# The mask's centre from the mean-free image, sample 0's first chunk masked in two row parts, and the instruction orders relaid

## The edit

The two ramp-weighted sums (`mr`) are taken from the image minus its group mean, which is known after `gq`, and multiplied by the reciprocal standard deviation later, in `mc`; before, they read the normalised image that `gn` writes. Two of the five small steps of `mc` become one. For sample 0's chunk 0 the mask's addition, its product, the relu and the column difference (`md`, `mx`, `relu`, `wv`) are done in two parts, rows 0 to 14 and the rest. The identity matrix is loaded after the convolution's weights, and TensorE's first matmuls wait for the group-mean matrix alone. The order lists of all engines are laid anew, for all samples.

```diff
-        means = [(group_mean[:, :], t["group_mean"]), (ident[:, :], t["ident"])]
+        means = [(group_mean[:, :], t["group_mean"])]
...
+        def rows_of(s, c, part):
+
+            return (slice(0, PART_ROW), slice(PART_ROW, HH))[part] if s == 0 and c == 0 else slice(0, HH)
+
...
+        PART_ROW = HH // 2 + 1
...
                     sp.dma_start(conv_w[:, c, :, :], t["conv_w"][:, c, :, :]).then_inc(s_conv[c], 16)
+                sp.dma_start(ident[:, :], t["ident"]).then_inc(s_ident, 16)
...
+                    if half == 1 and inner_terms == 0 and c == 0:
+                        pe.wait_ge(wino_in[0], 2)
...
+                def relu(s, c, part=0, *_):
+
+                    act.wait_ge(mask_vec, mask_at(s, c, 11 + part))
+                    v = inner(c)[:, rows_of(s, c, part), :]
+                    nc.scalar.activation(v, v, ACT.Relu).then_inc(relu_done, 1)
...
+                def wv(s, c, part=0):
+
+                    dve.wait_ge(relu_done, c + 1 + (1 if c else part))
+                    rows = (slice(0, PART_ROW + 1), slice(PART_ROW + 1, HH + 2))[part] if c == 0 else slice(0, HH + 2)
+                    nc.vector.tensor_tensor(wino_v[:, c, rows, :], pad[:, c, rows, 0:WW], pad[:, c, rows, 2:WW + 2], ALU.subtract).then_inc(wino_in[c], 1)
...
+                    dve.wait_ge(gn_act[CONV_GN][c], gn_at(CONV_GN, s, 1))
+                    by = ramp[:, :].unsqueeze(2 - a).broadcast_to([P, HH, WW])
+                    nc.vector.scalar_tensor_tensor(out=img(msk[:, :]), in0=img(x_of(s)[:, c, :]), scalar=nmean[CONV_GN][:, c:c + 1],
+                                                   in1=by, op0=ALU.add, op1=ALU.mult,
+                                                   accum_out=s1[:, c, a:a + 1]).then_inc(mask_vec, 1)
+
+                def ms(s, c):
+
                     dve.wait_ge(gn_act[CONV_GN][c], normed(CONV_GN, s))
-                    by = ramp[:, :].unsqueeze(2 - a).broadcast_to([P, HH, WW])
-                    nc.vector.scalar_tensor_tensor(out=img(msk[:, :]), in0=inner(c), scalar=1.0, in1=by, op0=ALU.mult, op1=ALU.mult,
-                                                   accum_out=s1[:, c, a:a + 1]).then_inc(mask_vec, 1)
...
-                    nc.vector.tensor_scalar(cen[:, 0, c, :], s1[:, c, :], total[:, c:c + 1], None, ALU.mult).then_inc(mask_vec, 1)
+                    nc.vector.tensor_scalar(cen[:, 0, c, :], s1[:, c, :], rstd[CONV_GN][:, c:c + 1], total[:, c:c + 1], ALU.mult, ALU.mult).then_inc(mask_vec, 1)
...
-                    nc.vector.tensor_scalar(cen[:, 1, c, :], cen[:, 2, c, :], MAGIC, None, ALU.subtract).then_inc(mask_vec, 1)
-                    dve.wait_ge(mask_vec, mask_at(s, c, 8))
-                    nc.vector.tensor_scalar(cen[:, 3, c, :], cen[:, 1, c, :], 1.0, -STEP, ALU.subtract, ALU.mult).then_inc(mask_vec, 1)
+                    nc.vector.tensor_scalar(cen[:, 3, c, :], cen[:, 2, c, :], MAGIC + 1.0, -STEP, ALU.subtract, ALU.mult).then_inc(mask_vec, 1)
...
+                def md(s, c, part=0):
...
+                def mx(s, c, part=0):
```

The head of VectorE's list (the lists of the other engines and the rest of this one are moved about in the same way):

```diff
-mr.0.0@0 mr.1.0@0 ms.0@0 mc.0@0 mb.0@0 md.0@0 mx.0@0 mr.0.1@0 wv.0@0 mr.1.1@0 ms.1@0 mc.1@0 mb.1@0 md.1@0 mx.1@0
-wv.1@0 ww.1@0 wu.0@0 ww.0@0 wu.1@0 wa.0@0 wb.0@0 wa.1@0 wa.2@0 wb.1@0 wb.2@0 kron.0@0 kron.1@0 wa.3@0 wb.3@0
+mr.0.0@0 mr.1.0@0 ms.0@0 mc.0@0 mb.0@0 md.0.0@0 md.0.1@0 mx.0.0@0 mx.0.1@0 mr.0.1@0 wv.0.0@0 mr.1.1@0 ms.1@0 mc.1@0
+wv.0.1@0 mb.1@0 md.1@0 mx.1@0 wv.1@0 ww.1@0 wu.0@0 ww.0@0 wu.1@0 kron.0@0 wa.0@0 wb.0@0 wa.1@0 wb.1@0 wa.2@0 wb.2@0
```

More of the change, by code:

```diff
@@ L119 @@
 SP_ORDER = """
[L120 to L129, removed]
+load.1@1 load.0@1 sx.0.2@0 bcw.0@0 bl.0@0 sx.1.3@0 bcw.1@0 cl.0@0 bl.1@0 cl.1@0 bcw.2@0 sx.2.2@0 sx.2.3@0 sx.2.0@0
+bl.2@0 sx.2.1@0 bl.3@0 cl.3@0 cl.2@0 bl.5@0 bl.4@0 spill@0 load.0@2 cl.4@0 load.1@2 bl.6@0 cl.5@0 sx.3.3@0 sx.3.0@0
+sx.3.1@0 sx.3.2@0 bl.7@0 bl.9@0 cl.6@0 cl.8@0 bl.8@0 cl.7@0 spill@1 bcw.0@1 bl.0@1 sx.0.2@1 cl.0@1 cl.9@0 sx.1.3@1
+bcw.1@1 bl.1@1 back@0 sx.2.2@1 cl.1@1 bcw.2@1 sx.2.1@1 bl.2@1 sx.2.0@1 sx.2.3@1 bl.3@1 cl.3@1 bl.4@1 cl.2@1 cl.4@1
+bl.6@1 cl.5@1 bl.5@1 sx.3.0@1 sx.3.2@1 sx.3.1@1 sx.3.3@1 cl.6@1 bl.7@1 spill@2 load.1@3 load.0@3 bl.8@1 bl.9@1 cl.7@1
+cl.9@1 bcw.0@2 bl.0@2 bcw.1@2 bl.1@2 bcw.2@2 cl.8@1 sx.0.2@2 sx.1.3@2 cl.1@2 cl.0@2 bl.2@2 sx.2.0@2 sx.2.3@2 sx.2.2@2
+cl.2@2 sx.2.1@2 bl.3@2 bl.5@2 bl.4@2 store.0@0 store.1@0 back@1 cl.3@2 cl.5@2 bl.6@2 cl.4@2 sx.3.1@2 sx.3.0@2 sx.3.2@2
+sx.3.3@2 cl.6@2 bl.7@2 cl.7@2 cl.8@2 bl.8@2 bl.9@2 cl.9@2 bcw.0@3 sx.0.2@3 cl.0@3 bcw.1@3 bl.0@3 bl.1@3 sx.1.3@3
+sx.2.2@3 cl.1@3 bcw.2@3 sx.2.3@3 bl.2@3 sx.2.0@3 sx.2.1@3 cl.3@3 bl.4@3 bl.3@3 cl.2@3 cl.4@3 bl.5@3 bl.7@3 cl.5@3
+bl.6@3 sx.3.0@3 sx.3.1@3 sx.3.3@3 store.0@1 sx.3.2@3 store.1@1 back@2 cl.6@3 cl.8@3 cl.7@3 bl.8@3 bl.9@3 cl.9@3
 store.0@2 store.1@2 store.0@3 store.1@3
@@ L139 @@
[L139 to L143, removed]
@@ L194 @@
-up.0.1.7@3 down.0.1.3@3 down.0.1.4@3 down.0.1.5@3 up.0.1.8@3 down.0.1.6@3 down.0.1.7@3 down.0.1.8@3
+wc.1.2@0 wc.1.3@0 wc.2.2@0 wc.2.3@0 gm1.2.0@0 wc.3.0@0 gm2.2.0@0 gm1.0.1@1 comb@0 wc.3.2@0 turn.1.0.0@0 turn.1.0.1@0
+wc.3.3@0 turn.1.0.2@0 turn.1.0.3@0 wc.3.1@0 up.1.0.0@0 up.1.0.1@0 up.1.0.2@0 gm1.2.1@0 up.1.0.3@0 up.1.0.4@0
+down.1.0.0@0 up.1.0.5@0 down.1.0.1@0 up.1.0.6@0 down.1.0.2@0 down.1.0.3@0 gm2.2.1@0 up.1.0.7@0 down.1.0.4@0 up.1.0.8@0
+down.1.0.5@0 turn.1.1.0@0 turn.1.1.1@0 down.1.0.6@0 turn.1.1.2@0 turn.1.1.3@0 down.1.0.7@0 gm1.0.0@1 up.1.1.0@0
@@ new lines @@
+up.1.1.1@0 down.1.0.8@0 gm2.0.0@1 up.1.1.2@0 up.1.1.3@0 down.1.1.0@0 up.1.1.4@0 down.1.1.1@0 down.1.1.2@0 down.1.1.3@0
+gm1.3.0@0 up.1.1.5@0 up.1.1.6@0 down.1.1.4@0 up.1.1.7@0 up.1.1.8@0 down.1.1.5@0 gm2.3.0@0 gm2.0.1@1 down.1.1.6@0
+down.1.1.7@0 down.1.1.8@0 gm1.3.1@0 gm2.3.1@0 f1@0 f2@0 f3@0 yi.0@0 v.0@0 conv.0.0@1 v.1@0 conv.0.1@1 bc.0@0
+conv.0.2@1 bc.1@0 conv.0.3@1 conv.0.4@1 v.2@0 conv.0.5@1 bc.2@0 red.0@0 red.1@0 z@0 conv.1.0@1 conv.1.1@1 conv.1.2@1
+cen.0@0 conv.1.3@1 conv.1.4@1 conv.1.5@1 gm1.2.0@1 conv.2.0@1 gm2.2.0@1 yi.1@0 var.0@0 red.2@0 turn.1.0.0@1
@@ new lines @@
+turn.1.0.1@1 red.3@0 turn.1.0.2@1 turn.1.0.3@1 conv.2.1@1 cen.1@0 up.1.0.0@1 up.1.0.1@1 up.1.0.2@1 yi.2@0 var.1@0
+up.1.0.3@1 conv.3.0@1 v.3@0 conv.3.1@1 conv.3.2@1 red.4@0 conv.2.2@1 conv.2.3@1 conv.2.4@1 conv.2.5@1 conv.3.3@1
+conv.3.4@1 conv.3.5@1 red.5@0 gm1.0.0@2 down.1.0.0@1 down.1.0.1@1 gm1.2.1@1 up.1.0.4@1 up.1.0.5@1 gm2.0.0@2 gm1.0.1@2
+gm2.2.1@1 down.1.0.2@1 down.1.0.3@1 up.1.0.6@1 red.6@0 up.1.0.7@1 turn.1.1.0@1 turn.1.1.1@1 turn.1.1.2@1 turn.1.1.3@1
+down.1.0.4@1 down.1.0.5@1 up.1.0.8@1 up.1.1.0@1 gm2.0.1@2 down.1.0.6@1 down.1.0.7@1 up.1.1.1@1 up.1.1.2@1 red.7@0
@@ new lines @@
+down.1.0.8@1 up.1.1.3@1 down.1.1.0@1 down.1.1.1@1 up.1.1.4@1 up.1.1.5@1 up.1.1.6@1 up.1.1.7@1 down.1.1.2@1
+down.1.1.3@1 cen.2@0 down.1.1.4@1 up.1.1.8@1 gm1.3.0@1 var.2@0 down.1.1.5@1 down.1.1.6@1 down.1.1.7@1 gm2.3.0@1
+down.1.1.8@1 yi.3@0 red.8@0 conv.0.0@2 conv.0.1@2 conv.0.2@2 gm1.3.1@1 gm2.3.1@1 f1@1 red.9@0 f2@1 f3@1 conv.0.3@2
+bc.0@1 bc.1@1 conv.0.4@2 v.0@1 conv.0.5@2 red.10@0 v.1@1 v.2@1 conv.1.0@2 conv.1.1@2 red.11@0 conv.1.2@2 yi.0@1
+cen.3@0 conv.1.3@2 var.3@0 red.0@1 red.1@1 bc.2@1 conv.1.4@2 cen.0@1 conv.1.5@2 conv.2.0@2 var.0@1 yi.1@1 bo.0@0
@@ new lines @@
+gm1.2.0@2 conv.2.1@2 bo.1@0 conv.2.2@2 z@1 conv.2.3@2 gm2.2.0@2 red.2@1 conv.2.4@2 turn.1.0.0@2 turn.1.0.1@2
+conv.2.5@2 turn.1.0.2@2 turn.1.0.3@2 red.3@1 up.1.0.0@2 up.1.0.1@2 up.1.0.2@2 yi.2@1 cen.1@1 conv.3.0@2 up.1.0.3@2
+conv.3.1@2 var.1@1 gm1.1.0@0 red.4@1 conv.3.2@2 conv.3.3@2 conv.3.4@2 gm1.1.1@0 conv.3.5@2 v.3@1 up.1.0.4@2 gm1.2.1@2
+down.1.0.0@2 down.1.0.1@2 down.1.0.2@2 up.1.0.5@2 up.1.0.6@2 gm2.2.1@2 down.1.0.3@2 up.1.0.7@2 up.1.0.8@2 down.1.0.4@2
+red.5@1 turn.1.1.0@2 turn.1.1.1@2 down.1.0.5@2 turn.1.1.2@2 turn.1.1.3@2 down.1.0.6@2 down.1.0.7@2 up.1.1.0@2
@@ new lines @@
+up.1.1.1@2 down.1.0.8@2 up.1.1.2@2 up.1.1.3@2 up.1.1.4@2 up.1.1.5@2 down.1.1.0@2 down.1.1.1@2 down.1.1.2@2
+down.1.1.3@2 up.1.1.6@2 gm1.3.0@2 down.1.1.4@2 up.1.1.7@2 up.1.1.8@2 down.1.1.5@2 down.1.1.6@2 gm2.3.0@2 down.1.1.7@2
+down.1.1.8@2 red.6@1 red.7@1 gm1.3.1@2 cen.2@1 gm2.3.1@2 yi.3@1 var.2@1 z@2 f1@2 red.8@1 gm2.1.1@0 gm2.1.0@0 f2@2 f3@2
+gm1.0.0@3 gm1.0.1@3 turn.0.0.0@0 turn.0.0.1@0 bc.0@2 gm2.0.0@3 turn.0.0.2@0 red.9@1 turn.0.0.3@0 turn.0.1.0@0
+up.0.0.0@0 up.0.0.1@0 bc.1@2 gm2.0.1@3 bc.2@2 turn.0.1.1@0 up.0.0.2@0 up.0.0.3@0 down.0.0.0@0 v.0@2 up.0.0.4@0
@@ new lines @@
+up.0.0.5@0 down.0.0.1@0 v.1@2 down.0.0.2@0 up.0.0.6@0 up.0.0.7@0 turn.0.1.2@0 down.0.0.3@0 down.0.0.4@0 up.0.0.8@0
+turn.0.1.3@0 down.0.0.5@0 up.0.1.0@0 up.0.1.1@0 down.0.0.6@0 up.0.1.2@0 up.0.1.3@0 down.0.0.7@0 down.0.0.8@0 red.10@1
+red.11@1 up.0.1.4@0 cen.3@1 down.0.1.0@0 down.0.1.1@0 down.0.1.2@0 up.0.1.5@0 down.0.1.3@0 v.2@2 up.0.1.6@0 up.0.1.7@0
+yi.0@2 var.3@1 up.0.1.8@0 down.0.1.4@0 down.0.1.5@0 down.0.1.6@0 down.0.1.7@0 down.0.1.8@0 red.0@2 red.1@2 conv.0.0@3
+conv.0.1@3 conv.0.2@3 cen.0@2 yi.1@2 var.0@2 conv.0.3@3 conv.0.4@3 conv.0.5@3 conv.1.0@3 red.2@2 conv.1.1@3 conv.1.2@3
@@ new lines @@
```

(85 more changed lines are left out.)

205 lines of the change are left out of this document (71 added, 134 removed).

## The program it belongs to

```python
x = x + _L0_conv_ref(_gn(x), ...)   # masked 3x3 convolution: the change is here
x = x + _L1_conv_ref(_gn(x), ...)   # upsample, leaky relu, clip, downsample
x = x + _L2_conv_ref(_gn(x), ...)   # state-space scans on three levels
x = x + _L3_conv_ref(_gn(x), ...)   # as L1

# in L0, per channel of the normalised image x (28 x 28):
sumX = jnp.maximum(x.sum((2, 3)), 1e-09)
mu_x = jnp.maximum(jnp.round((ix * x).sum((2, 3)) / sumX), 1.0)
mu_y = jnp.maximum(jnp.round((iy * x).sum((2, 3)) / sumX), 1.0)
m = jnp.abs(posX - mu_xg) + jnp.abs(posY - mu_yg)
m = jnp.maximum(1.0 - m * mask_weight, -1.0)        # 1.0 where filt is not 1
x_relu = jnp.maximum(x * m, 0.0)
out = conv3x3(x_relu, weight) + bias
```

## Where the time went without the edit

| | before |
|---|---|
| time, median of 3 | 847.93 us (845.13 to 850.09) |
| profiled execution, its time and the span of its slowest core | 851.72 us, 849.9 us |
| busy in that span: TensorE matmul, VectorE, ScalarE | 731.3, 723.4, 544.1 us (86%, 85%, 64%) |
| busy from 0 to 20 us: TensorE matmul, VectorE, ScalarE | 2.50, 8.18, 10.55 us |
| granted TensorE clock, mean of that core | 0.928 to 0.948 over the cores, 0.937 on core 0 |

### Its profile

How to read it: one execution, slowest core, us unless ns; L and a number is a source line. 1 busy time by engine, 2 the same in 40 slices (tenths; PEclk the granted TensorE clock), 3 DMA queues, 4 the chain that set the end, 5 groups by cost and what they waited for, 6 DMA issues and landing times.

```text
span 849.9 us, 11261 instructions; the slowest of 8 cores (838.1 to 849.9 us)
## 1 busy us (share of the span) xinstructions
PE 731.3 (86%) x4164; PEld 495.7 (58%) x4164; DVE 723.4 (85%) x670; ACT 544.1 (64%) x1095; POOL 1.8 (0%) x5
## 2 busy tenths in 40 slices
...
GB/s 222 133 1 1 77 71 202 62 72 152 81 95 72 122 178 58 47 180 153 48 41 57 128 101 141 135 89 92 0 112 131 129 58 144 141 76 1 20 20 39
...
## 3 DMA queue, kind: packets, MB, share of 16 engines
...
...
## 4 chain that ended last, share of the span: by engine, by line
PE 32%; DVE 28%; issue 18%; DMA 11%; ACT 10%; SPq 2%; DVEq 0%; ACTq 0%
DVE hb L1571 12%; PE ps L906 8%; PE ps L928 7%; DMA dx_t<-dx 6%; DVE hb L1587 5%; PE ps L871 4%; DVE hb L1553 4%; DMA b_t<-scr 3%; PE ps L842 2%; PE ps L884 2%; ACT da L1293 2%; DVE ys L1452 2%; PE ps L1025 2%; ACT da L1288 2%; PE ps L962 1%
## 5 line engine op out<-in xcount | busy, mean ns | idle before, releaser
L1571 DVE TENSOR_TENSOR_SCAN hb<-da,hb 128x1570 f32<-128x1570 f32 (+2 forms) x88 | 286.0, 3275 | 5.1 <-ACT da L1288 3.5
L928 PEld LDWEIGHTS ps<-down_k,ys 121*128 121x128 f32 x1152 | 141.8, 197 | 29.4 <-DVE ys L1452 11.5
L928 PE MATMUL ps<-down_k,ys 121*128 121x66 f32 (+2 forms) x1152 | 145.9, 280 | 15.0 <-DVE ys L1452 12.4
L906 PE MATMUL ps<-xt,up_k 123*121 123x256 f32 (+2 forms) x512 | 149.8, 434 | 10.3 <-ACT ys L1202 5.5
L842 PE MATMUL ps<-pad,conv_w 128*128 128x392 f32 x432 | 151.2, 497 | 1.1 <-ACT pad L1182 1.1
L1293 ACT ACTIVATE da<-dx_t,a_neg 128x784 f32<-128x784 f32 x128 | 114.0, 942 | 49.0 <-DVE hb L1571 30.2
L1587 DVE TENSOR_TENSOR hb<-hb,c_t 128x3136 f32<-128x3136 f32 (+1 forms) x48 | 143.5, 3008 | 0.2
L1202 ACT ACTIVATE ys<-ps 121x512 f32<-121x512 f32 x144 | 84.0, 593 | 79.9 <-PE ps L906 61.8
L1553 DVE TENSOR_TENSOR hb<-dx_t,b_t 128x3136 f32<-128x3136 f32 x32 | 109.0, 3418 | 13.2 <-PE ps L1025 5.0
L842 PEld LDWEIGHTS ps<-pad,conv_w 128*128 128x128 f32 x432 | 80.7, 190 | 61.3 <-issue 5.2
L906 PEld LDWEIGHTS ps<-xt,up_k 123*121 123x121 f32 x512 | 83.8, 192 | 54.1 <-ACT ys L1202 23.5
...
...
## 6 DMA issues: line engine op xcount, KB each, us to landing
...
```

Source lines behind the costliest of these rows:

```text
L906: mm = nc.tensor.matmul(out[0:KP, at:at + len(tiles) * P], up_k[1 - p][0:KP + 2, 4 * a + b, :], x16[0:KP + 2, pa[0]:pa[-1] + 1:2, pb[0]:pb ...
L928: mm = nc.tensor.matmul(img(ps[:, reg, 0:17 * WW])[:, h + h0:h + h1, w + w0:w + w1], ys[0:KP, y % NY, at + n * P:at + (n + 1) * P], down_k ...
L1571: nc.vector.tensor_tensor_scan(h, a, b, 0.0, ALU.mult, ALU.add).then_inc(scan_done, 1)
```

## A guess before measuring

It took sample 0's mask chain to bound the start, and a full VectorE (99.14 of 100 us) samples 1 to 3. Sum: 847.9 - 2.8 - 1.0, about 844 us, 8 times in 10 between 837 and 851.

## Timing with the edit

Run time went up by 1.2%.

In the measurement on record the changed kernel took 859.43 us (median of four, 858.4 to 861.17) against 848.09 us before: 1.0119 of it, 95% interval 1.0086 to 1.0152, slower by 11 us. Two later measurements of the same kernel gave another picture: 847.48 us against 848.99 us (0.9982, 0.9963 to 1.0001) and 849.50 us against 848.09 us (1.0009, 0.9983 to 1.0035).

What follows compares the result with a forecast made beforehand.

Steps and rivals of the forecast that it cites:

- the relaid lists: New orders for all samples: could not be priced from the profile, counted as zero with a wide spread.
- The start: Sample 0's mask chain before TensorE: first convolution matmul about 3.1 us earlier, 2.8 us net.
- the identity matrix's load: Sample 0's first small matmul no longer waits for this transfer, issued after the group-mean matrix: 0.5 us.
- the ramp sums: Sample 0's two weighted sums on VectorE start behind the group mean, in its idle time: 2.0 us leave the chain.
- a small step: Sample 0's mask chain: one step of 0.17 us goes with its gap, 0.2 us.
- the row parts: Sample 0's mask: column difference halves, part of the relu hides, less two more instruction starts: 0.4 us.
- The shorter chains of samples 1 to 3: Mask beside the scans, VectorE full: earlier sums gain nothing by themselves, six small steps less save about 1 us.
- The other side: An input spread or row load 8 us later in one sample, ending about 852 us; slower by over 0.5%: 0.15.

## Review

### Why the prediction missed

**What the outcome comes from.** The prediction was 844 us, with a range of 837 to 851 us; the measurement on record is 859.4 us. The main cause is TensorE's clock: in each of the four measured runs one or two pairs of neighbouring cores had mean clocks of 0.901 to 0.915, and in the profiled one cores 0 and 1 were granted 0.81 for about 160 us, from 400 to 561 us. They ended at 852.7 and 856.6 us, the six others at 838.1 to 842.6 us, and the slowest core sets the time. (Of the other three runs only the mean clocks are known.) In 23 further runs the same kernel had such a pair in 7; the other 16, in two measurements, took medians of 846.9 and 848.2 us, as the kernel before did (848.9 and 848.0 us). So of the 15 us between forecast and record some 12 are this stretch. The prediction's sum has no term for TensorE's clock: that is the larger of the two steps that failed. The other is the term of zero for the relaid lists, which cost some 3 us of a typical core.

**The start: right.** The prediction held that a shorter mask chain of sample 0 moves everything behind it. It had the first convolution matmul 3.1 us earlier: 0.5 us from the identity matrix's load, 2.0 us from the ramp sums, 0.2 us from a small step, 0.4 us from the row parts. Measured is 2.8 us (19.86 to 17.10 us, medians of the cores). Between the two profiles' slowest cores each of the four terms shows: the first small matmul came 0.64 us earlier; the sums, at 7.58 us, no longer stand behind the normalised image, which takes another 1.92 us off; the small steps are 0.14 us shorter; from the mask's addition to the first matmul it is 3.76 us instead of 4.09 us, 0.33 us for the row parts. With the lists of before behind the new start the gain also reached the end; with the relaid lists it did not.

**The shorter chains of samples 1 to 3: not told apart.** They were put at about 1 us. With the new code and start, and the lists of before, a typical core gained 3.4 and 2.8 us in two measurements, where the sum of start and shorter chains was 3.8 us. The start alone, at 2.8 us, explains most of what was measured or all of it.

**The relaid lists: the term that failed.** The prediction counted the new orders of all engines "as zero with a wide spread". They cost 3 us of a typical core, as the changed kernel's cores have a median span of 842.2 and 842.7 us where the same code with the lists of before has 839.1 and 839.7 us (before: 842.5 us in both). So even without the stretch the change as a whole is no gain. The loss is there by the end of sample 0's scans: the gate behind them starts at 299.3 us with the relaid lists (median of the cores, in an execution without 0.81), at 292.8 us with the lists of before and the new code, at 296.2 us in the kernel before. Part of it is won back: at the gate of sample 1 the difference is 2.7 us (465.6 against 462.9 us).

VectorE's waits show part of the loss. Over the whole execution VectorE of a typical core (median of eight) waits 70.2 us for ScalarE with the relaid lists and 61.2 us with the lists of before and the new code, while its waits for TensorE fall from 32.6 to 29.0 us. Up to 128 us, three waits on core 0 make the difference (us in total, times, longest). With the relaid lists:

```profile
DVE dx L1542 <- ACT dx L1261: 11.7, 2, 7.2
DVE dist L1507 <- ACT dist L1180: 4.2, 2, 3.7
DVE msk L1479 <- ACT nmean L1115: 3.5, 1, 3.5
```

and with the lists of before and the new code, where the third does not occur:

```profile
DVE dx L1540 <- ACT dx L1259: 8.3, 2, 4.6
DVE dist L1505 <- ACT dist L1178: 1.5, 2, 1.0
```

The third is sample 1's ramp sums, which the relaid lists put so early that they wait for sample 1's group mean. Later TensorE's clock is lower as well. From 180 to 260 us, core 0 of the changed kernel, measured again:

```profile
180.00:260.00 80.00, 70.61 (x381) 48.18 (x380) 77.40 (x68) 63.35 (x155) 0.00 (x0) 0.89 0.35 91
```

and core 0 of the new code with the lists of before:

```profile
180.00:260.00 80.00, 68.08 (x400) 45.82 (x399) 78.85 (x69) 64.62 (x160) 0.00 (x0) 0.98 0.38 98
```

Fewer matmuls are done in more busy time (381 in 70.61 us against 400 in 68.08 us), at a mean clock of 0.89 against 0.98 (0.84 to 0.94 against 0.96 to 0.98 over the cores), and VectorE does 1.45 us less. No run separates the moved entries, so which of them brings this on is open.

**The other side: the wrong one.** The prediction's way to a loss was a transfer that comes 8 us later, which would end at 852 us. Nothing of that size shows. VectorE's waits for transfers, over the whole execution, come to 12.3 us on a typical core with the relaid lists, and to 13.4 us with the lists of before and the new code; near 720 us there is now a wait of up to 5.7 us, and those of up to 4.4 us near 495 us are gone. The 16.79 us that the prediction took from the chain of waits are the time of the transfer; ScalarE, which it released, had stood idle for 2.45 us, as the timeline of the kernel before has it:

```profile
381.82 0.95 ACT L1293 ACTIVATE da<-dx_t,a_neg 128x784 f32<-128x784 f32 x1 [2.45 <-DMA dx_t<-dx]
```

**What stays open.** Whether the relaid lists make the stretch likelier. In the two later measurements it was 7 of 23 runs with the change, and 7 of 64 with the lists of before under either code; on record it was 4 of 4. That and the common place at 400 us speak for it, but no edit of this kernel's lists was seen to bring the stretch or to take it away, so it is argued and not shown. Nor is it known why the measurement on record met it every time: at a rate of 7 in 23, four of four would come about once in a hundred. The two later measurements were made on one chip; which chip the first one had is not on record, so a difference between chips is not excluded.
